# Softmax weights of two attentions as one f32 stationary operand instead of two f16 halves

### Which function is being tuned?

```python
# layer 0: 32 query heads of 16, 8 key/value heads, keys and values are both ctx
scores = jnp.einsum('bkgsd,bktd->bkgst', qh, kh) * scale
attn = jax.nn.softmax(scores, axis=-1)
out = jnp.einsum('bkgst,bktd->bkgsd', attn, vh)
# then 8 experts, top 2: gates * gelu(x @ expert_w + b), summed, @ out_w
# layer 1: 16 heads of 32, causal, projected queries, keys and values
scores = jnp.where(causal, jnp.einsum('bhqd,bhkd->bhqk', qh, kh) * inv_sqrt_d, min)
attn = jax.nn.softmax(scores, axis=-1)
out = jnp.einsum('bhqk,bhkd->bhqd', attn, vh) @ Wout.T
# then silu(gate) * up @ w_down
x = x + jnp.tanh(g_xattn[0]) * _L0_xattn_ref(_layernorm(x), ctx_512, ctx_512)   # and so on, four times
```

### Which lines change?

ScalarE exponentiates each bank of scores once, to f32, into one of eight slots. `weigh` multiplies these f32 weights, as the stationary operand, with f32 values: one matmul instruction on f32 operands in the place of three on f16. GpSimd's subtraction `weights_low` is gone, and so are the low half of the values of attention 1 (VectorE) and the f16 copies of the values of attention 0, which are now copied from the f32 input. The tiles `p_hi` and `p_lo` are gone.

```diff
 V0 = D0 + 1
+P0_SLOTS = 8
...
     extras0 = extras0[:, :, :, EXTRA0:EXTRA0 + 2 * EXTRAS].rearrange("p s (g j) (r k) -> p s g j r k", j=2, r=2)
-    vst0 = sb("vst0", [P, ST, KV0, 2, V0], F16)
-    vst1 = sb("vst1", [P, ST, H1, 2, V1], F16)
+    vst0 = sb("vst0", [P, ST, KV0, V0], F32)
+    vst1 = sb("vst1", [P, ST, H1, V1], F32)
     qT1, qT2 = sb("qT1", [P, 2, HEADS, P], F16), sb("qT2", [P, 2, HEADS, P], F16)
     kT1 = sb("kT1", [P, H1, S], F16)
-    p_hi, p_lo = sb("p_hi", [P, P_SLOTS, E], F16), sb("p_lo", [P, P_SLOTS, E], F16)
-    p32 = sb("p32", [P, RAW_SLOTS, E], F32)
+    p32 = sb("p32", [P, P0_SLOTS, E], F32)
...
 
-            def weights_low(n):
-
-                for u in (chunk(n, c) for c in chunks(n)):
-                    pool.wait_ge(exp_done, u + 1)
-                    pool.tensor_tensor(p_lo[:, u % P_SLOTS], p32[:, u % RAW_SLOTS], p_hi[:, u % P_SLOTS],
-                                       ALU.subtract).then_inc(plo_ok, 1)
-
...
                 deviation(k)
-            pool.memset(vst0[:, :, :, 0, D0:], 1.0)
-            pool.memset(vst0[:, :, :, 1, D0:], 0.0)
-            pool.wait_ge(cx_lo, 1)
-            for part in range(2):
-                ins = pool.tensor_copy(vst0[:, :, :, part, 0:D0], cx[:, part].rearrange("p c (g d) -> p c g d", d=D0))
-            ins.then_inc(vst0_ok, 1)
+            pool.memset(vst0[:, :, :, D0:], 1.0)
+            pool.wait_ge(ctx_in, 16)
+            pool.tensor_copy(vst0[:, :, :, 0:D0], ctx[:, :, :].rearrange("p c (g d) -> p c g d", d=D0)).then_inc(vst0_ok, 1)
             pool.memset(bias_raw, 0.0).then_inc(bias_zero, 1)
             pool.wait_ge(wscale_ok, 1)
             for i in range(STEPS0):
-                if i < UNITS0:
-                    weights_low(i)
                 if i == 2:
                     pool.wait_ge(m_done, M_AT["keys0", 3] + 1)
                     pool.memset(kst1[:, :, :, 3 * D1:], 0.0).then_inc(kst1_zero, 1)
                     pool.wait_ge(kst1_zero, 1)
                     pool.memset(kst1[:, :, :, 3 * D1:3 * D1 + EXTRAS], 1.0).then_inc(kst1_const, 1)
-                    pool.memset(vst1[:, :, :, 0, D1:], 1.0)
-                    pool.memset(vst1[:, :, :, 1, D1:], 0.0).then_inc(vst1_const, 1)
+                    pool.memset(vst1[:, :, :, D1:], 1.0).then_inc(vst1_const, 1)
...
             for s in range(SLOTS1):
-                if 0 <= s - 3 < G1:
-                    weights_low(UNITS0 + s - 3)
...
             for s in range(SLOTS1):
-                if 0 <= s - 3 < G1:
-                    weights_low(UNITS0 + G1 + s - 3)
...
                 act.wait_ge(k_done, u + 1)
-                if u >= P_SLOTS:
-                    act.wait_ge(o_done, UNIT_OF[u - P_SLOTS] + 1)
+                if u >= P0_SLOTS:
+                    act.wait_ge(o_done, UNIT_OF[u - P0_SLOTS] + 1)
                 scale = (D0 ** -0.5 / (Q0_SCALE * K0_SCALE) if n < UNITS0 else D1 ** -0.5 / (Q1_SCALE * K1_SCALE))
-                act.activation(p_hi[:, u % P_SLOTS], pK[u % 2][:, :], ACT.Exp, scale=scale)
-                if u >= RAW_SLOTS:
-                    act.wait_ge(plo_ok, u - RAW_SLOTS + 1)
-                act.activation(p32[:, u % RAW_SLOTS], pK[u % 2][:, :], ACT.Exp, scale=scale).then_inc(exp_done, 1)
+                act.activation(p32[:, u % P0_SLOTS], pK[u % 2][:, :], ACT.Exp, scale=scale).then_inc(exp_done, 1)
...
                             act.wait_ge(vst1_const, 1)
-                            product_high((kind, c), vst1[:, c, :, 0, 0:D1], V1_SCALE / (W_SCALE * K0_SCALE), vst1_hi)
+                            product_high((kind, c), vst1[:, c, :, 0:D1], V1_SCALE / (W_SCALE * K0_SCALE),
+                                         m_out[M_AT[kind, c] % 2])
...
                 dve.wait_ge(gates_ok, 1)
-                dve.tensor_scalar(rec[:, :], rec[:, :], tanh_g[:, 0:1], 1.0 / K0_SCALE, ALU.mult, ALU.mult).then_inc(rec_ok, 1)
+                dve.tensor_scalar(rec[:, :], rec[:, :], tanh_g[:, 0:1], None, ALU.mult).then_inc(rec_ok, 1)
...
                         dve.tensor_copy(kst1[:, c, :, D1:2 * D1], hi).then_inc(kst1_dup, 1)
-                if i == 4:
-                    for c in range(ST):
-                        product_low(("v", c), vst1[:, c, :, 1, 0:D1], vst1[:, c, :, 0, 0:D1],
-                                    V1_SCALE / (W_SCALE * K0_SCALE),
-                                    c + 1, vst1_hi)
...
                 us = [chunk(n, c) for c in chunks(n)]
-                pe.wait_ge(plo_ok, us[-1] + 1)
+                pe.wait_ge(exp_done, us[-1] + 1)
...
                             values = vst1[:, c, G1 * ((n - UNITS0) % G1) + h]
-                        for i, (p, q) in enumerate(PRODUCTS):
-                            weights = (p_hi, p_lo)[p][:, u % P_SLOTS, at:at + P]
-                            ins = pe.matmul(pO[:, width * h:width * (h + 1)], weights, values[:, q],
-                                            start=(c == 0 and i == 0), stop=(c == len(us) - 1 and i == len(PRODUCTS) - 1))
+                        ins = pe.matmul(pO[:, width * h:width * (h + 1)], p32[:, u % P0_SLOTS, at:at + P], values,
+                                        start=(c == 0), stop=(c == len(us) - 1))
```

More of the change, by code:

```diff
@@ L46 @@
 UNITS = UNITS0 + UNITS1
-P_SLOTS = 6
-RAW_SLOTS = 3
 BIAS_OUT, BIAS_ROUTER, BIAS_ROWS, BIAS_LOW = 8, 9, 10, 32
@@ L217, in build @@
     r_done, max_ok = sem("r_done"), sem("max_ok")
-    k_done, exp_done, plo_ok = sem("k_done"), sem("exp_done"), sem("plo_ok")
+    k_done, exp_done = sem("k_done"), sem("exp_done")
     o_done, o_ok = sem("o_done"), sem("o_ok")
@@ L221, in build @@
     kst1_zero, kst1_const, kst1_hi, kst1_dup = (sem(n) for n in ("kst1_zero", "kst1_const", "kst1_hi", "kst1_dup"))
-    vst1_const, vst1_hi = sem("vst1_const"), sem("vst1_hi")
+    vst1_const = sem("vst1_const")
     q1_zero, q1_const, q1_hi, q1_dup = (sem(n) for n in ("q1_zero", "q1_const", "q1_hi", "q1_dup"))
```

### What does the profiler show before the change?

The page is one execution under the profiler, slowest core; times in us unless marked ns, Lnnn a source line. Parts: engine busy times, 40 slices in busy tenths (PEclk is TensorE's granted clock), DMA queues, the critical chain, the costliest instruction groups (busy, mean ns, idle before and its releaser), DMA issues.

```text
span 252.3 us, 4385 instructions; the slowest of 8 cores (246.9 to 252.3 us)
## 1 busy us (share of the span) xinstructions
PE 205.3 (81%) x1676; PEld 117.1 (46%) x1676; DVE 181.7 (72%) x308; ACT 141.1 (56%) x231; POOL 103.2 (41%) x91
## 2 busy tenths in 40 slices
PE   1368575774899992999987898993997899999994
PEld 1246344463655531344445444451575545454441
DVE  5655899989699799688988989678695557333211
ACT  3448989996669861326587964656485450111100
POOL 2127844986645676071591700038756400000000
PEclk9999889597599997699999999999799999999999
DMA  3930333430044400842655762256272000100001
GB/s 71 365 94 0 99 100 142 147 106 0 3 166 169 151 18 0 280 144 79 237 180 169 198 218 86 83 158 255 88 249 86 3 3 0 44 0 0 0 3 42
DMA packets 9501, 26.70 MB, mean 106 GB/s; under 512 B 2422, under 2 KB 2806, under 8 KB 9480
## 3 DMA queue, kind: packets, MB, share of 16 engines
q1 hardware_dynamic: 9048, 26.37, 31.4%
q10 hardware_dynamic: 432, 0.04, 0.1%
HBM read 25.88 MB, written 0.52 MB: 105 GB/s over the span
## 4 chain that ended last, share of the span: by engine, by line
PE 44%; DVE 30%; ACT 14%; issue 6%; DMA 4%; POOL 2%; SPq 0%; ACTq 0%; DVEq 0%; POOLq 0%
PE pM L1265 18%; PE pO L1265 8%; PE pM L1255 6%; DVE qst L741 5%; DVE w_big L708 5%; ACT w_big L448 4%; ACT p L497 3%; ACT p_hi L494 3%; PE pT L1171 2%; DMA x<-in_x 2%; DVE acc L861 2%; PE pT L1297 2%; PE pR L1183 2%; DMA stage<-in_weights 2%; PE pO L1239 2%
## 5 line engine op out<-in xcount | busy, mean ns | idle before, releaser
L1265 PE MATMUL pM<-w_big,hid 128*128 128x512 f16 x360 | 89.4, 393 | 3.8 <-DVE w_big L708 3.1
L373 POOL TENSOR_TENSOR p_lo<-p,p_hi 128x512 f16<-128x512 f32 x44 | 57.8, 1325 | 38.5 <-ACT p L497 38.3
L1265 PEld LDWEIGHTS pM<-w_big,hid 128*128 128x128 f16 x360 | 34.3, 100 | 41.3 <-issue 8.2
L708 DVE SCALAR_TENSOR_TENSOR w_big<-stage,w_big 128x1024 f16<-128x1024 f32 x27 | 38.8, 1447 | 4.1 <-ACT w_big L448 4.0
L1171 PE MATMUL pT<-ident,qst 128*128 128x128 f16 x128 | 16.9, 239 | 26.5 <-DVE qT L725 11.2
L448 ACT ACTIVATE w_big<-stage 128x1024 f16<-128x1024 f32 x32 | 33.2, 1063 | 3.8 <-DMA stage<-in_weights 3.8
L741 DVE TENSOR_REDUCE qst<-pR 128x2 f16<-128x512 f32 (+1 forms) x48 | 29.2, 644 | 6.5 <-PE pR L1191 3.8
L494 ACT ACTIVATE p_hi<-pK 128x512 f16<-128x512 f32 x44 | 27.1, 616 | 9.2 <-PE pK L1204 4.2
L497 ACT ACTIVATE p<-pK 128x512 f32<-128x512 f32 x44 | 27.3, 621 | 0.0
L361 POOL TENSOR_TENSOR stage<-stage,wscale 128x1024 f32<-128x1024 f32 x8 | 17.3, 2157 | 22.9 <-ACT w_big L448 9.5
L1171 PEld LDWEIGHTS pT<-ident,qst 128*128 128x128 f16 x128 | 9.3, 103 | 35.9 <-DVE qst L741 17.9
(11 more groups left out here) (164 smaller groups left out, 357.1 us busy)
## 6 DMA issues: line engine op xcount, KB each, us to landing
stage<-in_weights SPq DMA_DIRECT2D x47, 512.0 KB, 4.0
x<-in_x SPq DMA_DIRECT2D x2, 256.0 KB, 6.1
out<-x SPq DMA_DIRECT2D x2, 256.0 KB, 2.1
sel<-in_sel SPq DMA_DIRECT2D x1, 320.0 KB, 8.4
ctx<-in_ctx SPq DMA_DIRECT2D x1, 128.0 KB, 2.7
ident<-in_ident SPq DMA_DIRECT2D x1, 64.0 KB, 8.3
ident<-in_ident ACTq DMA_DIRECT2D x1, 32.0 KB, 2.7
big_ident<-in_big_ident SPq DMA_DIRECT2D x1, 32.0 KB, 6.8
```

The lines of the kernel that those rows point to most:

```text
L373: pool.tensor_tensor(p_lo[:, u % P_SLOTS], p32[:, u % RAW_SLOTS], p_hi[:, u % P_SLOTS], ALU.subtract).then_inc(plo_ok, 1)
L708: dve.scalar_tensor_tensor(weight_half(n, 1), stage[:, n % W_SLOTS], W_SCALE, weight_half(n, 0), ALU.mult, ALU.subtract).then_inc(w_ok[n % ...
L1265: ins = pe.matmul(to[:, 0:w.shape[-1]], cols[:, p, k, :], w[:, q, k, :], start=(first and k == 0 and i == 0), stop=(last and k == KC - 1 a ...
```

### How fast was the old version?

| | before |
|---|---|
| time, median of 3 (lowest to highest) | 256.31 us (255.14 to 272.68) |
| the profiled execution: its time, its span | 254.27 us, 252.3 us |
| PE busy, and share of the span | 205.3 us, 81% |
| DVE | 181.7 us, 72% |
| ACT | 141.1 us, 56% |
| POOL | 103.2 us, 41% |
| the chain that ended last, by engine | PE 44%, DVE 30%, ACT 14%, issue 6%, DMA 4%, POOL 2% |

### What was predicted before the run?

VectorE was taken to bound attention 0, with three engines close in attention 1's first half. From 256.3 us, minus 10 us for removed work, plus 4 us for dearer f32 products: 250.0 us, with 243 to 260 us for 8 times in 10.

### Did it help?

Slower: a run takes 9.8% more time than it did.

| | before | after |
|---|---|---|
| time, median of 4 | 255.72 us | 280.45 us |
| lowest | 254.98 us | 280.34 us |
| ratio after / before | | 1.098, 95% interval 1.093 to 1.103 |
| span of the profiled execution | 252.3 us | 278.3 us |
| PE busy | 205.3 us | 246.7 us |

What follows compares the result with a forecast made beforehand.

Steps and rivals of the forecast that it cites:

- 130 ns for an f32 product: All attention units: each f32 product estimated at 130 ns, a unit of 8 at 1.04 us, 176 products at 22.9 us.
- While TensorE has idle time, in the first eleven units, it costs little.: Attention 0: dearer f32 products cost little in eleven units; the later 88 matmuls add 4.8 us, about 4 reaching the end.
- The strongest way to the other side: Attention: four passes per f32 product, about 220 ns; TensorE bounds attention 0; about 263 us; slower by over 2% given 0.19.
- The gain: Both attentions: removed exponentials and subtractions, with quieter GpSimd, give back 6 us in attention 0 and 4 in attention 1.
- the 1.14 us that the prediction had read in a quiet stretch: VectorE's weight splits: 1447 ns on average, one 1.14 us with GpSimd nearly idle; VectorE's work expected to shrink 4 to 6 us.
- Attention 1: Both halves of attention 1: removed work gives back 4 us together; f32 products there count among the 88 late matmuls.

### Why was the prediction wrong?

**The main cause.** The kernel became 24.7 us slower (255.72 to 280.45 us) for two reasons: TensorE's products of weights and values cost far more as f32 with 17 columns, and through most of attention 0 TensorE's clock stays at its lower level, 1.2 GHz (0.51 granted from 44 to 84 us, against 0.80 before). At the full clock the 8 products of a unit of attention 0 take 1.69 us, where the 24 f16 matmuls took 0.59 us; at the lower clock they take 3.23 us, and the scores beside them double as well. Attention 0 grew by 22.9 of the 26.0 us of the two profiled spans. With each product replaced by four f16 matmuls of 128 columns, 1.80 us a unit, the clock from 44 to 84 us was 1.00 and the kernel took 260.64 us: 11.8 us above the 248.82 us of the kernel with three narrow f16 matmuls for each product, and 19.8 us below the changed kernel. So some 12 us are TensorE's added time, some 20 us the lost clock, and 6 us come back from the removed work in the kernel with narrow f16 products, where TensorE leaves room for it. That the 20 us are the clock was shown with the f32 products themselves: with only their values widened from 17 to 128 columns, the clock was 1.00 on all eight cores, a unit took 1.79 instead of 3.23 us, and attention 0 ended at 87.9 to 90.0 us instead of 105.9 to 110.1 us.

**The term that was mis-sized.** The prediction took 130 ns for an f32 product, a little above the 110 ns of an f32 transpose. A product is two pairs of weight load and matmul, 1.69 us / 8 = 211 ns at the full clock and 404 ns at the lower one. An f32 transpose is one pair, at 110 ns; the row that I had used was right and the step from it to the product was wrong by a factor of two. The products were forecast to add 9.7 us to TensorE's work (22.9 against 13.2 us); its busy time rose by 41.4 us (205.3 to 246.7), the slower clock included. At 211 ns a product the same sum gives 24 us; the rest came with the lower clock, which lengthens the other matmuls too. The Trainium skill, page "TensorE: Matmul & The Clock Gate", section "LDWEIGHTS (loading the stationary operand)", puts a load at the number of its columns / 1.2 ns, from which an estimate for 128 columns is 107 ns, and its section "Weight-path perf modes — Fast Weight Load (FWL) and DoubleRow" keeps the fast load for types other than FP32. If the load sets the time of a pair, the trace agrees at the full clock, with 106 ns for each f32 pair against 25 ns for each f16 one; at the lower clock an f32 pair took 202 ns.

**"While TensorE has idle time, in the first eleven units, it costs little."** This step of the prediction, that idle time hides the dearer products in the first two thirds of attention 0, failed most. It counted on the 4.6 us of 15 in which TensorE was idle there. In the changed kernel TensorE was busy 38.20 of 40 us from 44 to 84 us, steps took 5.57 us, and the chain ran through TensorE almost alone. At the full clock the step would have held in part: with four f16 matmuls of 128 columns for each product, 1.80 us a unit, a step took 3.32 us, and the first half of the rows was through attention 0 only 4.2 us later than with three narrow f16 matmuls (55.23 against 51.02 us), for some 9.5 us of added matmul time in its eight units.

**The clock was missing from the sum.** All costs in the prediction were taken at the full clock, though the kernel before already showed 0.84 from 30 to 45 us. The 24 f16 matmuls of a unit hardly feel the level (0.59 us at 1.00, 0.63 us at 0.50), so nothing in the products' old rows pointed to it; the f32 products nearly double.

**The strongest way to the other side**, a rival of the forecast that the prediction held less likely, came nearer: about 220 ns a product, attention 0 bound by TensorE, 263 us. Its size of the product was right in part by luck: it had four loads for each product, and the trace has two pairs of load and matmul, 106 ns each, 211 ns together. The kernel with four f16 matmuls of 128 columns, 225 ns a product at the full clock, took 260.64 us. The rival fell short of 280 us by the clock. It was held too unlikely: its premise, that the f32 product costs more than one load, needed a better price than a guess of 130 ns.

**The gain** from the removed work was forecast as 10 us. One exponential and no subtraction, with f16 products kept at three, gave 5.9 us. VectorE's busy time fell by 8.8 us there (181.7 to 172.9), more than was forecast, but not all of it reached the end. Its splits fell from 1447 to 1367 ns, not to the 1.14 us that the prediction had read in a quiet stretch; that was a piece of the chain, and the split itself took 1214 ns. Its maxima stayed at 647 ns (644 before). Beside the f32 products the gain was nil in attention 0: with the second exponential and the subtraction put back, attention 0 ended at 109.70 us, against 110.13 us without them, and the kernel took 282.02 us.

**Attention 1** was forecast to change little: 4 us back from the removed work, and dearer products against it (48 of them, 2.6 us at 130 ns). It came out near that in its first half (-1.0 us) and lost 4.1 us in its second, where TensorE is full and the clock is high: 4 units at about 1.74 instead of 0.6 us are 4.6 us.

**What stays open:** which property of the stretch decides the clock. From 44 to 84 us f32 products with 17 columns gave 0.51, half as many of them 0.62 (0.50 up to about 74 us), f32 with 128 columns 1.00, and f16 with 17 columns and 64 matmuls a unit 0.98 and 0.91 on two cores. Neither f32 nor narrow columns alone did it, and no run here separates the two further. The fall itself came in or soon after a pause of TensorE, 1.39 us on the slowest core of the changed kernel and 1.12 us on another, while a pause of 1.12 us in the kernel with f32 values of 128 columns was followed by no fall; no run with narrow f32 products and without the pause was made.

### What carries over to other kernels?

Price an f32 product as two load-and-matmul pairs at the f32 load's price, for 17 to 128 columns alike: with 17 columns, three f16 matmuls (75 ns) are far cheaper than one f32 product (211 ns), and 128 columns come nearly for free (224 ns). They gave the clock back here, but made no gain of the change: the two cores that kept their clock took 254.5 and 257.0 us, against 246.9 to 252.3 us on the eight cores of the kernel before. Idle TensorE time at one clock is not idle time at the other: when a change fills TensorE with narrow f32 products, as here, redo the sum at the lower clock too, and read the granted clock of the stretch first. Relief of the other engines paid 5.9 us while TensorE had room and nothing that could be measured when it had none.

### What did the runs show of the hardware?

- An f32 product of 128 x 128 weights with 17, 33 or 128 columns takes 211, 214 to 220 and 224 ns at the full clock (units of 1.69, 1.71 to 1.76 and 1.79 us), so the columns hardly add to it; at the lower clock, with 17 columns, 404 ns.
- An f16 load and matmul with 17 columns takes 25 ns at the full clock and about 26 ns at the lower one (24 in 0.59 and 0.63 us).
- TensorE can be busy 38.20 of 40 us by the profile while it is granted 0.51; with wider values it was busy 37.38 of 40 us and granted 1.00. In these two runs the busy share in the profile doesn't tell which level is granted.
